# An ELU rewritten as a minimum and spread over three engines in a fused two-layer graph attention kernel

**Profiler page.** The page is one execution under the profiler, slowest core; times in us unless marked ns, Lnnn a source line. Parts: engine busy times, 40 slices in busy tenths (PEclk is TensorE's granted clock), DMA queues, the critical chain, the costliest instruction groups (busy, mean ns, idle before and its releaser), DMA issues.

```text
span 1316.4 us, 32777 instructions
## 1 busy us (share of the span) xinstructions
PE 1151.4 (87%) x12272; PEld 979.9 (74%) x12464; DVE 999.5 (76%) x2298; ACT 814.2 (62%) x1474; POOL 547.8 (42%) x607
## 2 busy tenths in 40 slices
PE   4669899898989989898998989899898988989775
PEld 2548778696877869687786968778697877868665
DVE  5578687887878788787878878787887878778572
ACT  4746677565667757566775656677675657756221
POOL 1436345353534535353453536345353534535220
PEclk9869999999999999999999999999999999999897
DMA  5000010101101010110101011010101101000000
GB/s 171 18 33 18 2 49 18 49 18 34 34 2 49 18 50 18 33 34 2 50 18 49 18 34 34 3 48 18 50 18 33 34 9 42 2 17 2 6 12 16
DMA packets 27978, 38.23 MB, mean 29 GB/s; under 512 B 1456, under 2 KB 18992, under 8 KB 27824
## 3 DMA queue, kind: packets, MB, share of 16 engines
q1 hardware_dynamic: 27824, 36.05, 8.5%
HBM read 27.66 MB, written 8.39 MB: 27 GB/s over the span
## 4 chain that ended last, share of the span: by engine, by line
PE 29%; issue 21%; POOL 19%; DVE 17%; ACT 13%; POOLq 0%; DVEq 0%; DMA 0%; ACTq 0%
PE b_banks L1116 6%; ACT SIGN L480 5%; PE b_banks L1132 5%; PE a_o L1086 4%; POOL LOWS L359 4%; POOL v_store L364 3%; POOL GLOWS L361 3%; PE a_o L1100 3%; POOL rest_store L351 2%; PE b_banks L990 2%; PE b_banks L991 2%; POOL X L369 2%; PE b_banks L992 2%; DVE weights L781 2%; PE a_g L1063 1%
## 5 line engine op out<-in xcount | busy, mean ns | idle before, releaser
L480 ACT ACTIVATE SIGN<-a_g,NEGR 128x512 int8<-128x512 f32 x512 | 309.3, 692 | 31.5 <-PE a_g L1063 26.1
L1116 PEld LDWEIGHTS b_banks<-V,weights 128*128 128x128 f32 x2048 | 238.1, 192 | 3.8 <-issue 1.2
L1116 PE MATMUL b_banks<-V,weights 128*128 128x129 f32 x2048 | 239.0, 275 | 0.8 <-DVE V L752 0.8
L1100 PE MATMUL a_o<-PARTS,HIGH 128*128 128x66 bf16 x6144 | 210.3, 194 | 15.2 <-DVE HIGH L764 15.2
L1100 PEld LDWEIGHTS a_o<-PARTS,HIGH 128*128 128x128 fp8e4 x6144 | 198.6, 98 | 0.0
L781 DVE SCALAR_TENSOR_TENSOR weights<-b_banks,SC_b,MASK 128x512 f32<-128x512 f32 x256 | 174.2, 742 | 8.0 <-PE b_banks L1063 7.0
L1132 PE MATMUL b_banks<-V,weights 128*128 128x257 f32 x512 | 137.2, 422 | 37.3 <-DVE weights L781 37.3
L990 PE MATMUL b_banks<-W_high,GT_high 128*128 128x258 f32 (+1 forms) x384 | 133.2, 347 | 21.3 <-DVE GT_low L735 19.8
L1132 PEld LDWEIGHTS b_banks<-V,weights 128*128 128x128 f32 x512 | 104.5, 211 | 61.2 <-issue 32.1
L359 POOL TENSOR_TENSOR LOWS<-MS,SS 128x132 f32<-128x132 f32 x128 | 71.3, 557 | 139.2 <-ACT SS L489 139.2
L991 PE MATMUL b_banks<-W_low,GT_high 128*128 128x258 f32 (+1 forms) x384 | 126.8, 330 | 0.0
(11 more groups left out here) (164 smaller groups left out, 2263.9 us busy)
## 6 DMA issues: line engine op xcount, KB each, us to landing
ADJ<-in_adj_dram SPq DMA_DIRECT2D x16, 1024.0 KB, 5.1
X<-in_x_dram SPq DMA_DIRECT2D x16, 512.0 KB, 4.0
out_dram<-OUT SPq DMA_DIRECT2D x16, 512.0 KB, 2.9
V<-in_L_gnn_W_dram SPq DMA_DIRECT2D x2, 512.0 KB, 8.3
WP<-in_L_gnn_W_proj_dram SPq DMA_DIRECT2D x1, 256.0 KB
weights<-in_L_gnn_W_att_dram SPq DMA_DIRECT2D x1, 256.0 KB
weights<-in_L_gnn_att_dst_dram SPq DMA_DIRECT2D x1, 256.0 KB, 8.9
weights<-in_L_gnn_att_src_dram SPq DMA_DIRECT2D x1, 256.0 KB, 8.7
```

Of the source, the lines that this page charges most:

```text
L480: ins = act.activation(SIGN[h % 2][:, b, :], a_g.t[:], ACT.Sign, bias=NEGR[:, b, h:h + 1])
L1100: ins = pe.matmul(bk.t[:, at:at + 2 * C0], HIGH[h % 2][:, j, b * P:(b + 1) * P].bitcast(F8), PARTS[:, k, j, h], start=(j == 0 and k == 0), ...
L1116: ins = pe.matmul(bk.t[:, at:at + F1 + 1], W[(p + h) % 2][:, j, b * P:(b + 1) * P], V1[:, j, h, :], start=(j == 0), stop=(j == NB - 1))
```

**Starting point.**

| | before |
|---|---|
| time, median of 3 (lowest to highest) | 1317.89 us (1317.24 to 1318.74) |
| the profiled execution: its own time, span | 1318.25 us, 1316.4 us |
| TensorE matmul (PE) busy | 1151.4 us, 87% |
| VectorE (DVE) busy | 999.5 us, 76% |
| ScalarE (ACT) busy | 814.2 us, 62% |
| GpSimd (POOL) busy | 547.8 us, 42% |
| chain that ended last | PE 29%, issue 21%, POOL 19%, DVE 17%, ACT 13% |

**Reference program.**

```python
h = maximum(layernorm(x), 0)
x = x + L0(h, adj)                                   # 8 heads, softmax attention, relu
h = maximum(layernorm(x), 0)
mask = (adj > 0) | eye
h = elu(gat_layer(h, mask, W1, a_src1, a_dst1, b1, concat=True))     # 4 heads of 128
h = gat_layer(h, mask, W2, a_src2, a_dst2, b2, concat=False)         # 1 head of 256
x = x + h
```

**Change tried.** With x the biased, transposed output, ELU(x) was max(x, 0) + exp(min(x, 0)) - 1, and is now min(exp(x) - 1, max(x, 0)). Before, ScalarE made `RL` and in two steps `EX`; head 0 was then finished by GpSimd in four steps, heads 1 to 3 by VectorE in three. Now ScalarE makes `RL` and `EX` in one step each, VectorE takes the minimum of every head in one step, ScalarE copies it to the high part, and GpSimd (heads 0 to 2) or VectorE (head 3) subtracts. In the program order the minimum stands on VectorE behind `outputs1(h)`, and the copy on ScalarE between `head_sums(h + 1)` and `signs(h + 3)`.

```diff
 gpsimd
-            def elu(n, h):
-                ... 4 tensor_tensor of 128x512
+            def elu_low(n, h):
+                pool.wait_ge(s_eh.sem, s_eh.after(n, h + 1))
+                pool.tensor_tensor(GT[1][:, h, :], EX, GT[0][:, h, :].bitcast(F32), ALU.subtract).then_inc(s_gt.sem, 1)
                 for h in range(H1):
-                    if Bt and h == 1:
-                        elu(nb, 0)
                     if A:
                         combine(na, h + 1)
+                    if Bt and h >= 1:
+                        elu_low(nb, h - 1)
 scalar, elu_parts
                 act.activation(RL, b_m.t[:], ACT.Relu, bias=b1c[:, h:h + 1])
-                act.activation(EX, b_m.t[:], ACT.Relu, bias=b1n[:, h:h + 1], scale=-1.0).then_inc(b_m.free.sem, 1)
-                act.wait_ge(b_m.free.sem, b_m.free.after(n, 4 + h))
-                act.activation(EX, EX, ACT.Exp, scale=-1.0).then_inc(s_ex.sem, 1)
+                act.activation(EX, b_m.t[:], ACT.Exp, bias=b1c[:, h:h + 1]).then_inc(b_m.free.sem, 1)
+
+            def elu_high(n, h):
+                act.wait_ge(s_elu.sem, s_elu.after(n, h + 1))
+                act.activation(GT[0][:, h, :], EX, ACT.Copy).then_inc(s_eh.sem, 1)
 scalar, joint
                     if A:
                         head_sums(na, h + 1)
+                    if Bt and h >= 1:
+                        elu_high(nb, h - 1)
+                    if A:
                         signs(na, h + 3)
...
                 if A:
                     head_sums(na, 5)
+                if Bt:
+                    elu_high(nb, 3)
+                if A:
                     signs(na, 7)
 vector, elu
-                dve.wait_ge(s_ex.sem, s_ex.after(n, h + 1))
-                dve.scalar_tensor_tensor(GT[0][:, h, :], EX, -1.0, RL, ALU.add, ALU.add).then_inc(s_el.sem, 1)
-                ... EX = (EX - 1) - GT[0], then GT[1] = EX + RL
+                dve.wait_ge(b_m.free.sem, b_m.free.after(n, 4 + h))
+                dve.scalar_tensor_tensor(EX, EX, -1.0, RL, ALU.add, ALU.min).then_inc(s_elu.sem, 1)
+
+            def elu_low(n, h):
+                dve.wait_ge(s_eh.sem, s_eh.after(n, h + 1))
+                dve.tensor_tensor(GT[1][:, h, :], EX, GT[0][:, h, :].bitcast(F32), ALU.subtract).then_inc(s_gt.sem, 1)
 vector, joint
                         outputs1(nb, h)
-                        if h >= 2:
+                        if h >= 1:
                             elu(nb, h - 1)
                     if A:
                         weights_a(na, h + 3)
...
                 if Bt:
                     elu(nb, 3)
+                if Bt:
+                    elu_low(nb, 3)
                 if A:
                     weights_a(na, 7)
```

More of the change, by code:

```diff
@@ L119, in gnn_kernel @@
         one = sb("one", [P, 1])
-        b1n = sb("b1n", [P, H1])
         power = sb("power", [P, NB])
@@ L192, in gnn_kernel @@
         s_hth = signal("ht_high_b", KB)
-        s_el = signal("elu_steps_dve", 2 * (H1 - 1))
+        s_elu = signal("elu_done", H1)
+        s_eh = signal("elu_high", H1)
         cst = signal("cst")
@@ L238, in gnn_kernel @@
         s_x1 = signal("x1_done", 2)
-        s_ex = signal("exp_done", H1)
-        s_em = signal("elu_steps_pool", 3)
         s_gt = signal("gt_done", H1)
@@ L521, in joint @@
                         act.wait_ge(wb_in.sem, wb_in.after(0, 16 * 8))
-                        act.wait_ge(cst_b.sem, 2)
                     row_exps("b", nb, b_m, 2)
@@ L600, in fold @@
                     dve.wait_ge(wb_in.sem, wb_in.after(0, 16 * 8))
-                    dve.tensor_scalar(b1n[:], b1c[:], -1.0, None, ALU.mult).then_inc(cst_b.sem, 1)
                 dve.tensor_tensor(pr, w, att.unsqueeze(1).to_broadcast([P, nk, nh, c]), ALU.mult).then_inc(setup.sem, 1)
```

**Outcome.**

| | before | after |
|---|---|---|
| time, median of 4 (lowest to highest) | 1317.57 us (1316.71 to 1318.74) | 1451.93 us (1449.28 to 1465.27) |
| profiled execution: its own time, span | 1318.25 us, 1316.4 us | 1450.85 us, 1449.1 us |
| granted TensorE clock, mean of the span | 0.96 | 0.922 |

A forecast was written before the change was run, and what follows sets the result against it. No single engine was taken as the limit; a ring through signs, sums, division, minimum and copy would cost 7.5 us per joint, 112 us over fifteen joints, giving about 1430 us, range 1390 to 1455.

The forecast's parts named there:

- That no engine is the limit, and that the order decides: Loop of a joint: no single engine limits; the change removes arithmetic but adds an order on ScalarE and VectorE.
- The first signs of the ring 4 us late: ScalarE, stage-a head 4: signs begin near 590.0 instead of 586.04, after division, minimum and copy; 4 us later.
- A ring of 8.8 us a turn: Signs to the following division's end, 7.39 us, plus VectorE's minimum (0.77) and ScalarE's copy (0.59) make 8.8 us.
- The last stretch, from the signs of head 6 to those of head 7, at 6.5 us: End of the loop: last signs come about 6.5 us after those before, at 614 against 605.66, 8 us late.
- The sum, 7.5 us a joint and 112 us: Last signs 8 us late, second-stage products 6.6; 7.5 us per joint taken, over fifteen joints 112 us.
- The other side, near 1240 us, if the signs have slack: Ring doesn't bind: GpSimd wait and shorter VectorE steps gain about 5 us, 16 times; chance of faster 0.05.
- ScalarE's first ELU step no longer waits for GpSimd's low part: ScalarE, ELU start: the wait for GpSimd, 36.0 us in the whole span, goes away; 2.2 us a joint.
- The shorter steps: VectorE: shorter steps gain some 3 us a joint if the signs have enough slack.

**Why the prediction was right on the cause, and which terms were off.**

The main cause of the 134 us (1317.57 to 1451.93 us) is an order. The change put ScalarE's copy of the high part ahead of the signs, and the minimum that the copy reads behind VectorE's division of the next head's sums; TensorE makes those sums only after a gate row that waits for the signs before. That closes a ring. With the copy moved behind the signs, and nothing else, the kernel took 1328.88 us; with the minimum moved ahead of the division, 1337.35 us; and the kernel before, with only a wait of the signs for the division put in, went from 1315.51 to 1368.22 us (one run). Some 38 of the 134 us are TensorE's clock, which fell after the waits that the ring made; the forecast left it out.

- **That no engine is the limit, and that the order decides: right.** VectorE lost 83 us of work and GpSimd 28, and the time still grew. ScalarE sat idle 195.0 us at the copy with the signs next in its program, and the 1328.88 us with the copy behind the signs show that these could have run. The Trainium skill, page "TensorE: Matmul & The Clock Gate", gives ScalarE and VectorE a strict first-in, first-out queue in the table at its head; the trace agrees, with up to 5.8 us in which ScalarE passed nothing over the waiting copy.
- **The first signs of the ring 4 us late: right.** From the signs of head 3 to those of head 4 took 11.55 us, against 7.87 before: 3.7 us late. The forecast took the end of the division in the trace before and added a minimum and a copy.
- **A ring of 8.8 us a turn: right in kind, 0.25 us too long.** At full clock a turn, from signs to signs, took 8.55 us. The minimum was put at 0.77 us and took 0.68; the copy was put at 0.59 and took 0.63, and the signs start 0.53 us after the copy.
- **The last stretch, from the signs of head 6 to those of head 7, at 6.5 us: too long.** It took 5.49 us.
- **The sum, 7.5 us a joint and 112 us: 22 us short, as a sum of two errors.** With useless TensorE products put into the waits of rounds 2 and 3 of the loop, all 30 turns between the signs of heads 4 and 6 took some 8.55 us, the clock was 1.00 through the loop of the joint read, and a joint took 83.33 us (104.70 to 1271.35 in 14 joints), 6.57 more than the 76.76 before, so the order alone was overestimated by 0.9 us a joint. What the sum lacked is the clock, for which it had no term: as the change stands a joint takes 85.91 us, 2.58 more. TensorE waited 2.3 to 2.6 us a turn for the signs, in 20 of 30 turns the sums behind the wait ran in part at the lower level, and such a turn took 10.0 to 10.2 us in place of 8.55. The products that filled those waits brought the time from 1451.93 to 1414.18 us. The Trainium skill, page "TensorE: Matmul & The Clock Gate", section "HAM oscillation — how this bites in real kernels", tells of a kernel in which each wait for DMA between pieces of matmul work lets the clock fall back, so that the next piece starts at the lower level. Here the waits are for ScalarE, and this trace agrees in part: behind one wait of 2.56 us the very next matmul, the gate row at 313.82, ran at a granted clock of 0.50, while behind another, at 660.68, the work began at 1.00 and was at 0.50 within 1.5 us. That 1451.93 us lies within the forecast's 1390 to 1455, 3 us below its upper end, is in part luck: the clock was left out, and a ring and a last stretch taken too long made good some of it.
- **The other side, near 1240 us, if the signs have slack: wrong in its gain too.** Even with the ring open, by the copy moved behind the signs, the time was 1328.88 us, not below before. The forecast said that ScalarE's first ELU step no longer waits for GpSimd's low part, 2.2 us a joint; with the ring open it waited 34.8 us in all, in 48 waits, where it had been 36.0 us in 16, as GpSimd now makes the low part of three heads. The shorter steps gave little: the stretches from the signs of head 3 to those of head 6 took 20.51 us together against 20.72 before. The stretch from the signs of head 6 to those of head 7 then took 7.90 us against 6.80; there the last head now passes from ScalarE to VectorE, where its minimum took 1.56 us, and back before the signs. That this stretch makes the remaining 13 us is read from the trace and not isolated.

**What to carry to other kernels.**

When a step is handed to another engine, look at what stands behind it in that engine's program and at what the step waits for; if what it waits for needs, over any number of engines, the instruction just behind it a round earlier, a ring is closed, and its turn is the sum of all links, however little each engine has to do. Such a ring can be forecast from the trace of the kernel before, by adding the links between two starts of the same instruction. A step that isn't urgent belongs behind the one that frees the next engine: here one swap of this kind was worth 123 us.

**What the runs showed that was not expected.**

A wait on TensorE cost twice, as the wait and as slower matmuls after it: 38 of 134 us. In the kernel before with nothing but the added wait of the signs, TensorE waited 1.2 to 1.6 us a turn and the clock in the loop stayed at 1.00; in the changed kernel it waited 2.3 to 2.6 us and the clock fell in 20 of 30 inner turns. 63.0 us of useless matmuls in those waits made the kernel 38 us faster than without them; the same products, added in round 1 too, where TensorE had no such wait, cost some 28 us.
